# Value stage of a two-layer convolution and scan kernel: three taps of one tile through ScalarE products and accumulating DMAs

### What is the reference?

```python
qkv = conv(x, w_qkv, 1x1) + b_qkv
qkv = conv(qkv, w_dw, 3x3, per channel) + b_dw
q, k, v = split(qkv, 3)
...                                    # q, k are normalized per channel over all pixels
attn = softmax(einsum('bhcn,bhdn->bhcd', q, k) * temperature)
out = einsum('bhcd,bhdn->bhcn', attn, v)
x = x + conv(out, w_out, 1x1) + b_out
...                                    # layer 1: group norm, scans over rows and columns
```

### Which lines change?

Tile 0 gets three taps on TensorE instead of four. For tile 1, taps 1 to 3 are now made by ScalarE as products of half a chunk (128x1024) into two buffers, and each product is added to acc by an accumulating DMA that GpSimd issues; VectorE does the remaining five. ScalarE makes the products of chunk c in step c, two after each of the first three evictions of chunk c+1. VectorE's order is new: tiles 2 and 0 in turn, then 2 and 1, then tile 1 alone. To make room for the buffers, constants that only the earlier stages use leave memory with these stages, and the identity is copied into a tile of its own.

```diff
-V_PE_TAPS = (ALL_TAPS[:4], (), ())
+V_PE_TAPS = (ALL_TAPS[:3], (), ())
+V_DMA_TAPS = ALL_TAPS[1:4]
...
+def v_dve_order():
+
+    mine = {0: ALL_TAPS[len(V_PE_TAPS[0]):], 1: ALL_TAPS[1 + len(V_DMA_TAPS):], 2: ALL_TAPS[1:]}
+    tiles = [2, 0] * len(mine[0]) + [2, 1] * (len(mine[2]) - len(mine[0]))
+    tiles += [1] * (len(mine[1]) - tiles.count(1))
+    ops = [(j, mine[j][tiles[:n].count(j)]) for n, j in enumerate(tiles)]
+    return [(j, tap, max((m for m in range(n) if ops[m][0] == j), default=None)) for n, (j, tap) in enumerate(ops)]
...
-    ops = dve_order(V_PE_TAPS)
+    ops = v_dve_order()
+    NPR = 2 * len(V_DMA_TAPS)
+    NR = R // 2
...
+        prod = [sb(ctx, f"v_prod{h}", [128, HPX]) for h in range(2)]
...
+                for c in range(NCH):
+                    pool.wait_ge(s_acc, 2 * c + 1)
+                    for k in range(NPR):
+                        h = k % 2
+                        pool.wait_ge(s_prod, NPR * c + k + 1)
+                        pool.dma_start(acc[c % 2][1][:, h * HPX:(h + 1) * HPX], prod[h][:, :], accum_op=ALU.add).then_inc(s_added[h], 16)
...
+                def product(c, k):
+                    tap, h = V_DMA_TAPS[k // 2], k % 2
+                    dy, dx = tap
+                    before = NPR // 2 * c + k // 2
+                    if before > 0:
+                        act.wait_ge(s_added[h], 16 * before)
+                    nc.scalar.activation(prod[h][:, :].rearrange("p (r w) -> p r w", w=W), y[c % 2][1][:, dy + NR * h:dy + NR * h + NR, dx:dx + W],
+                                         ACT.Copy, scale=v128[:, 3, VEC_TAP + 3 * dy + dx:VEC_TAP + 3 * dy + dx + 1]).then_inc(s_prod, 1)
...
-                        for q in range(3):
+                    for q in range(3):
+                        if nxt:
                             evict_y(c + 1, q)
+                        if c < NCH:
+                            for h in range(2):
+                                product(c, 2 * q + h)
...
                             dve.wait_ge(s_acc, 2 * c + j)
+                            if j == 1:
+                                for h in range(2):
+                                    dve.wait_ge(s_added[h], 16 * (NPR // 2) * (c + 1))
```

More of the change, by code:

```diff
@@ L103, in build @@
         with ExitStack() as conv:
-            sel = sb(conv, "sel", [128, 3, 384])
-            gavg = sb(conv, "gavg", [KC, KC])
             gmat = sb(conv, "gmat", [128, 4, 128])
-            mask = sb(conv, "mask", [KC, KC])
             v128 = sb(conv, "v128", [128, 5, 11])
[L109 to L115, removed]
+            ident = sb(conv, "ident", [128, 128])
             bias_y = sb(conv, "bias_y", [128, 4, 2])
@@ L127, in build @@
             with ExitStack() as first:
+                sel = sb(first, "sel", [128, 3, 384])
+                gavg = sb(first, "gavg", [KC, KC])
+                mask = sb(first, "mask", [KC, KC])
+                v96 = sb(first, "v96", [KC, 2, 6])
+                wout = sb(first, "wout", [KC, 2, C])
+                scale1 = sb(first, "scale1", [KC, 4])
+                shift1 = sb(first, "shift1", [KC, 4])
+                gn_tmp = sb(first, "gn_tmp", [KC, 20])
+                moments = sb(first, "moments", [KC, 4, 2])
                 wraw = sb(first, "wraw", [KC, 2, 3 * C])
@@ L134, in build @@
                     NPX=NPX, UNITS=UNITS, NCH=NCH, x_cm=x_cm, x_in=x_in, acc=acc, y=y, sel=sel, gavg=gavg, mask=mask,
-                    v128=v128, v96=v96, v_scan=v_scan, amat=amat, wout=wout, wraw=wraw, wfold=wfold, bias_y=bias_y, bias_yc=bias_yc,
+                    v128=v128, v96=v96, v_scan=v_scan, amat=amat, wout=wout, wraw=wraw, wfold=wfold, bias_y=bias_y, bias_yc=bias_yc, ident=ident,
                     scale=scale1, shift=shift1, gn_tmp=gn_tmp, moments=moments, w_qkv=w_qkv, w_out=w_out, a_mat=a_mat,
@@ L146, in build @@
                             b=b, NPX=NPX, UNITS=UNITS, UR=UR, NCH=NCH, PT=PT, H=H, W=W, x_cm=x_cm, x_in=x_in, y=y, acc=acc,
-                            wfold=wfold[b], bias_y=bias_y, v128=v128, ident=ident, gram=gram, sq_norm=sq_norm)
+                            wfold=wfold[b], bias_y=bias_y, v128=v128, ident=sel[:, 0, 0:128], gram=gram, sq_norm=sq_norm)
                         attention_phase(nc, sb, pb, sem,
@@ L154, in build @@
                 NPX=NPX, UNITS=UNITS, UR=UR, NCH=NCH, H=H, W=W, xc=xc, x1_d=x1_d, y=y, acc=acc,
-                w=(wv_a, wv_b, wv_d), m=(vm_a, vm_b, vm_d), bias_y=bias_y, bias_yc=bias_yc, v128=v128, ident=ident,
+                w=(wv_a, wv_b, wv_d), m=(vm_a, vm_b, vm_d), bias_y=bias_y, bias_yc=bias_yc, v128=v128, ident=ident[:, :],
                 gmat=gmat, v_scan=v_scan, co=co)
@@ L165, in stats_phase @@
 def stats_phase(nc, sb, pb, sem, loop, *, NPX, UNITS, NCH, x_cm, x_in, acc, y, sel, gavg, mask, v128, v96, v_scan,
-                amat, wout, wraw, wfold, bias_y, bias_yc, scale, shift, gn_tmp, moments, w_qkv, w_out, a_mat, vec128, vec96, vec_scan,
+                amat, wout, wraw, wfold, bias_y, bias_yc, ident, scale, shift, gn_tmp, moments, w_qkv, w_out, a_mat, vec128, vec96, vec_scan,
                 select, gavg_d, mask_d, w_v, wv_raw, wv_a, wv_b, wv_d, gmat, g_mat):
@@ L269, in _ @@
                 nc.vector.tensor_copy(scale_t[:, :], ps[:, 9:12]).then_inc(s_fold, 1)
-                dve.wait_ge(s_fold, 10)
+                nc.vector.tensor_copy(ident[:, :], sel[:, 0, 0:128]).then_inc(s_fold, 1)
+                dve.wait_ge(s_fold, 11)
                 for dst, at, j in ((wv_a[0], 0, 0), (wv_a[1], 0, 1), (wv_b, C, 2), (wv_d, C + 128, 2)):
@@ L273, in _ @@
                     nc.vector.tensor_scalar(dst[:, :], wv_raw[:, at:at + n], scale_t[:, j:j + 1], None, ALU.mult).then_inc(s_fold, 1)
-                dve.wait_ge(s_fold, 14)
+                dve.wait_ge(s_fold, 15)
 ALL_TAPS = tuple((dy, dx) for dy in range(3) for dx in range(3))
 QK_PE_TAPS = (ALL_TAPS[:3], ALL_TAPS[:2], ())
-V_PE_TAPS = (ALL_TAPS[:4], (), ())
+V_PE_TAPS = (ALL_TAPS[:3], (), ())
+V_DMA_TAPS = ALL_TAPS[1:4]
 def dve_order(pe_taps):
@@ L685, in v_phase @@
     s_acc, s_dw, s_diag = sem("v_acc_started"), sem("v_dw_ops"), sem("v_diag")
+    s_prod, s_added = sem("v_products"), [sem(f"v_products_added{h}") for h in range(2)]
     s_mix, s_x1, s_cp = sem("v_mixed"), sem("v_x1"), sem("v_copied")
```

### What does the profiler show before the change?

One profiled execution on the slowest core, in us unless ns is written; L12 is line 12 of the kernel. 1 busy time (PEld: TensorE's weight loads), 2 busy tenths in 40 slices (PEclk: granted clock), 3 DMA queues, 4 the chain that ended last, 5 costly groups with the idle time before them and its releaser, 6 DMA issues. The chain is left out here.

```text
span 7182.4 us, 74131 instructions
## 1 busy us (share of the span) xinstructions
PE 6452.5 (90%) x26770; PEld 3286.1 (46%) x26770; DVE 6399.1 (89%) x5008; ACT 3734.5 (52%) x4785; POOL 126.2 (2%) x414
## 2 busy tenths in 40 slices
PE   0059999999979999999979999999995999979998
PEld 0025555555545555555544444444442444434444
DVE  7769999999969999999969999999995888867776
ACT  0026556555545565565545666666654777732221
POOL 0000000000000000000000000000000111100000
PEclk9999999999989999999989999999997999989999
DMA  9941111111011111111114555555555899979997
GB/s 257 250 102 34 28 35 35 26 35 35 18 36 28 35 31 30 35 32 29 26 64 141 176 175 176 172 179 176 168 175 153 224 256 263 260 273 390 380 383 316
DMA packets 696452, 1012.18 MB, mean 141 GB/s; under 512 B 12800, under 2 KB 603616, under 8 KB 653248
## 3 DMA queue, kind: packets, MB, share of 16 engines
q1 hardware_dynamic: 696256, 1009.52, 45.1%
HBM read 707.48 MB, written 301.99 MB: 141 GB/s over the span
## 5 line engine op out<-in xcount | busy, mean ns | idle before, releaser
L538 DVE SCALAR_TENSOR_TENSOR acc<-y,v,acc 128x2048 f32<-128x2048 f32 x1344 | 3050.8, 2342 | 140.9 <-ACT acc L466 70.8
L925 DVE SCALAR_TENSOR_TENSOR acc<-y,v,acc 128x2048 f32<-128x2048 f32 x672 | 1529.3, 2336 | 30.3 <-ACT acc L837 30.3
L349 PE MATMUL y_ps<-x_in,wfold 96*128 96x512 f32 x3072 | 1461.2, 600 | 10.6 <-issue 7.1
L396 PE MATMUL tap_ps<-y,diag 128*128 128x512 f32 x2560 | 1112.0, 593 | 0.4
L447 ACT ACTIVATE y<-y_ps,bias_y 128x512 f32<-128x512 f32 x768 | 527.3, 687 | 606.5 <-PE y_ps L349 606.5
L396 PEld LDWEIGHTS tap_ps<-y,diag 128*128 128x128 f32 x2560 | 479.1, 189 | 587.8 <-issue 584.1
L349 PEld LDWEIGHTS y_ps<-x_in,wfold 96*128 96x128 f32 x3072 | 534.8, 191 | 435.9 <-issue 430.3
L466 ACT ACTIVATE acc<-tap_ps,v 128x512 f32<-128x512 f32 x512 | 351.9, 687 | 704.0 <-PE tap_ps L396 704.0
L363 PEld LDWEIGHTS t_ps<-sel,acc 128*128 128x128 f32 x3072 | 387.9, 142 | 454.9 <-issue 353.3
L363 PE MATMUL t_ps<-sel,acc 128*128 128x128 f32 x3072 | 508.8, 275 | 70.3 <-DVE acc L538 52.5
L1060 ACT ACTIVATE h_u<-h_x,u_add,u_mul 128x1024 f32<-128x1024 f32 x192 | 417.7, 2242 | 182.0 <-DVE h_h L1154 161.6
(11 more groups left out here) (179 smaller groups left out, 7014.1 us busy)
## 6 DMA issues: line engine op xcount, KB each, us to landing
x_in<-x_cm SPq DMA_DIRECT2D x64, 1536.0 KB, 9.0
x_half<-xc SPq DMA_DIRECT2D x64, 1536.0 KB, 10.3
res<-xc SPq DMA_DIRECT2D x64, 1536.0 KB, 10.7
x_d<-xb SPq DMA_DIRECT2D x96, 1024.0 KB, 8.5
h_x<-x_d SPq DMA_DIRECT2D x96, 1024.0 KB, 9.1
part_d<-h_x SPq DMA_DIRECT2D x96, 1024.0 KB, 8.5
w_x<-x_d SPq DMA_DIRECT2D x48, 2048.0 KB, 17.2
w_p<-part_d SPq DMA_DIRECT2D x48, 2048.0 KB, 12.9
```

The source lines that it names most:

```text
L349: ins = nc.tensor.matmul(dst[:, 0:n], wfold[:, k, 128 * j:128 * j + 128], xt[:, k, u * 512:u * 512 + n], start=(k == 0), stop=(k == 1))
L396: ins = nc.tensor.matmul(tap_ps[u % 2][:, :], diag[:, pe_taps.index((j, (dy, dx))), :], yview(y[s][j], dy, dx, q * UR, UR), start=(n == 0) ...
L538: nc.vector.scalar_tensor_tensor(a, yview(y[s][j], dy, dx, 0, R), v128[:, j, tap:tap + 1], a, ALU.mult, ALU.add).then_inc(s_dw, 1)
L925: nc.vector.scalar_tensor_tensor(a, y[s][j][:, dy:dy + R, dx:dx + W], v128[:, 3 if j < 2 else 4, tap:tap + 1], a, ALU.mult, ALU.add).then_ ...
```

### How fast was the old version?

| | before |
|---|---|
| median of 3 executions | 7181.19 us (7169.32 to 7184.91) |
| profiled execution, its own time | 7184.25 us |
| its span | 7182.4 us |
| TensorE busy | 6452.5 us, 90% |
| VectorE busy | 6399.1 us, 89% |
| ScalarE busy | 3734.5 us, 52% |
| GpSimd busy | 126.2 us, 2% |
| VectorE taps of the value stage (L925) | 672, 1529.3 us busy |
| first and last tap of the value stage begin | 3743.8 us, 5468.6 us |

### What was expected?

TensorE was taken to set the value stage's pace, 3.5 us shorter per chunk: 108 us over 31 chunk periods, less some 8 us, so 7181 - 100 = 7081 us. Likeliest 7083 us, range 7068 to 7180.

### Faster or slower?

The kernel now needs 2.5% more time.

| | before | after |
|---|---|---|
| median | 7183.05 us (4 runs, 7169.32 to 7185.46) | 7359.18 us (4 runs, 7343.80 to 7365.36) |
| span of the profiled execution | 7182.4 us | 7358.7 us |
| work ahead of the value stage ends | 3712.2 us | 3736.4 us |
| value stage, to the first ScalarE work of the scan | 1825.5 us | 1982.7 us |
| one step of the value stage (mean of 30) | 53.6 us | 57.9 us |

The ratio is 1.0246, 95% interval 1.0225 to 1.0267: the change made the kernel slower.

What follows compares the result with a forecast made beforehand.

Steps and rivals of the forecast that it cites:

- What the lighter engines gain: Value stage, per chunk: TensorE drops from about 54.1 to 50.6 us and sets the pace; VectorE drops from 54.2 to 49.7.
- The new work on ScalarE: Value stage: six products of 1.02 us each, 6 us per chunk, go mostly into ScalarE's idle time.
- The adds: Value stage: adds carry 3.1 MB per chunk beside 9.5 MB at DMA share 0.52; they fit even at double cost.
- The way to the other side: ScalarE's queue: 15 us adds delay the last convolution eviction 10 us; chunk 60 us, kernel near 7370; chance of slower 0.22.
- 8 us for the start and small waits: Value stage: some 8 us off the gain, as VectorE's second operation needs all tile 0 tap evictions, and for small waits.

### Why was the prediction wrong?

The prediction was 7083 us, 100 us faster (its sum gives 7081; nothing hangs on the difference); measured were 7359 us, 176 us slower. Its points one by one:

- **What the lighter engines gain: right.** It said that TensorE, with one tap less, would set a step of 50.6 us in place of 54.1. With the products made but the three accumulating DMAs per half left out, a step took 50.7 us from the third on (54.1 to 54.2 before), TensorE was full, and the kernel took 7088.6 us. In the mean of all 30 steps, with the short first one, that is 50.5 us (53.6 before). The mechanism and the size both hold as long as no add is made.
- **The new work on ScalarE: right.** Six products of about 1.15 us (1.02 was predicted) went into its idle time; in the same run TensorE did not wait for them.
- **The adds: here it failed.** The step was that the adds cost nothing: by bytes they fit even at double cost, and an add would take under 10 us. An add did take under 10 us, 9.0 in the median; what failed was that this would be hidden. Adds do cost double: 2.7 us of all DMA engines for 0.5 MB against 1.3 us when the same DMAs only copy. The Trainium skill says of the adds of a collective ("Collectives: The Full Stack", section "The bandwidth ceiling: the fold count and why AG ≠ RS ≠ AR") that such an add needs two source reads and so passes bytes at half the rate of a copy. For this kernel's own adds the trace agrees: 7.0% of the DMA engines' time against 3.6% for the copies. But the bytes were not the limit (DMA share 0.77 between 3900 and 5196 us). The time to landing was. It was 9.0 us in the median and up to 13.5. In the two steps looked at one by one it was longest for the second pair, issued at 4299 and 4302 us (12.0 and 13.1 us) and at 4360 and 4364 us (9.8 and 11.1 us); the pair ahead of it, issued while the store ran, took 8.0 and 10.3 us. And three adds per half stand in a row in each step.
- **The way to the other side: named, but at the wrong threshold.** The rival was that a product, waiting for the add two before it, holds up ScalarE's queue and with it the last eviction that TensorE's taps need; it was put at adds of 15 us and a step of 60 us. It happened at 9.0 us, with a step of 57.9. The prediction does not say how many waits it counted. In fact the second pair of products waits, then the third pair waits again (1.82, 1.68, 5.15 and 2.79 us in one step, from 4296 to 4315 us), 11.7 us a step in all. Three squares and three copies, 9.3 us in all, come between the last product and the eviction, so that this came 10 us late.

The main cause of the measured outcome is therefore the landing time of the accumulating DMAs in a chain with one buffer per half: ScalarE waits for it ahead of an eviction that TensorE needs, and VectorE waits for its end. With adds of an eighth of the bytes and every wait kept, the step was 50.5 us and the kernel took 7104.6 us; with no adds 7088.6 us; with whole adds 7359.2 us. The excess of a step, 57.9 less 50.5, is 7.4 us, and splits in two by the run in which ScalarE waited for no add and GpSimd kept the adds in order (7239.5 us, a step of 53.9): 4.0 us are ScalarE's queue and not the traffic, which that run kept whole (DMA share 0.82); 3.4 us remained. There three adds of some 9.6 us, one behind the other, ended after VectorE wanted tile 1, and TensorE stood idle 2.5 us a step, 2.0 of them for VectorE's taps; the rest is put down to the lower clock (0.98). That order can't be dropped: the Trainium skill ("DMA: Bandwidth & Descriptors", section "Rules for kernel authors") says that an add reads its destination and writes it later, and that another write landing in between is lost, so each must wait for the one before; no run here shows such a loss. The split is a subtraction between two kernels and not of independent parts: the later adds hide behind ScalarE's wait while that is there.

Seen from TensorE, between 3900 and 5196 us, a step took 58.4 us against 50.7 without the adds: 5.4 us more idle, mostly in front of the taps, and 2.3 us of lower clock. After an idle of 7.01 us the granted clock stood at 0.50, the 1.2 GHz level, and 24 taps took 13.44 us, not 10.5. The prediction had no term for this.

Two terms lie outside the steps. At the stage's end the memset of the last edge rows had moved behind the last chunk's adds in GpSimd's queue, and VectorE stood idle for 36.7 us; with the memset put ahead of them the value stage was 29.4 us shorter. The prediction took GpSimd's queue for empty and missed this. It also took off 8 us for the start and small waits. Up to the first edge copy the stage was in fact 3 us shorter, but the first step, which has no mixing, grew from 36.1 to 41.4 us even without the adds, and to 50.6 us with them.

The account of the spans: 131 us by steps, 30 us at the end of the stage, 3 us less at its start, 24 us more ahead of it, 5 us less behind it. The 24 us are most likely not the change's: nearly all of them arise in the first stage, which reads x at the pace of its loads and whose end lay at 429 us before and 452 us after. In five further kernels, with the same program in that stage as the changed one, it lay at 451, 434, 429, 427 and 423 us. What makes it vary was not tried.

### What carries over to other kernels?

When work is handed to a DMA with a completion that someone waits for, cost the landing time in the busy part of the step, times the number that must follow one another, and not only the bytes. Ask whose queue holds the wait: a wait for a buffer placed in an in-order queue ahead of an eviction is a wait of TensorE, so keep such waits off the queue that feeds the bottleneck. That alone did not make this change pay: with ScalarE freed of the waits the kernel took 7239.5 us, 1.007 of the kernel before, as the adds still had to follow one another. More product buffers were not tried; the same run suggests that they would not have been enough either. And when an idle queue gets a loop, look at what stood behind it: a small memset that another engine needs must go ahead of the loop's last round.

### What did the runs show of the hardware that was not expected?

- An accumulating DMA between on-chip buffers took twice the DMA engines' time of a copy of the same bytes (2.7 against 1.3 us for 512 KB), but landing was only a third longer (9.0 against 6.7 us), and an eighth of the bytes still took 6.0 us to land in the busy stage. Of the 9.0 us most is thus not the add's own DMA time (2.7 us); how much is fixed and how much is sharing the engines with the store and the loads was not separated.
- The response is steep: 3.0 us less landing between 3900 and 5196 us (9.0 to 6.0, small adds) took 7.4 us off a step, and 1.9 us less (9.0 to 7.1, copies) took 5.5. Both runs also took less of the DMA engines' time (share 0.63 and 0.70, not 0.77), which was not separated.
- The unchanged first stage, bound by its loads, varied between 423 and 452 us over seven profiles, 0.4% of the kernel: as much as many changes are worth.
